# Decoder layer with routed experts on one core: the first half's expert choice moved ahead of the last group's lag mixing, the last chunk's gathers counted by sequence

### What is the reference?

```python
x = x + attention(layernorm(x))                       # 16 heads, causal, rotary
h = layernorm(x)                                      # second sublayer, 16 heads of 8 features
Q, K, V = h @ wq, ctx @ wk, ctx @ wv
corr = irfft(rfft(Q) * conj(rfft(K)))                 # along the 128 tokens
top_vals, top_idx = top_k(corr, 4); w = softmax(top_vals)
out = sum_i w[i] * roll(V, top_idx[i])                # roll within the 8 features of a head
x = x + out @ wo
xf = layernorm(x)                                     # third sublayer
gates = softmax(xf @ router_w)                        # 14 routed experts
top_v, top_i = top_k(gates, 2)                        # normalised weights of the two chosen
x = x + sum_k top_v[k] * expert[top_i[k]](xf) + shared_0(xf) + shared_1(xf)
# expert(h) = silu((h * rsqrt(mean(h*h)) * rms_w) @ W1) @ W2, hidden width 256
```

### What does the change do?

VectorE's order around the first half's choice was `top_lags(7)`, `mix_lags(7)`, `choose(0)`, `add_crossed(6)` with its statistics, `plan(0)`, `add_crossed(7)` with its statistics. It becomes `top_lags(7)`, `choose(0)`, `mix_lags(7)`, `plan(0)`, `add_crossed(6)`, `add_crossed(7)`, and then the statistics of groups 4 to 7 together (those of groups 4 and 5 were taken with their additions too). TensorE does the shared experts' first product and `rank(0)` ahead of `turn_mix(7)`, and ScalarE the matching activations ahead of `copy_mix(7)`. TensorE's 45 tile offsets are read by two register loads instead of three. The gathers go sequence by sequence, both experts of one sequence after another; in the last chunk each sequence has a semaphore of its own, and VectorE waits for and combines one sequence at a time.

```diff
--- before.py
+++ after.py
@@ -266,7 +266,8 @@
         tile_turned, tile_copied = sem("tile_turned"), sem("tile_copied")
         tile_multiplied, tile_activated = sem("tile_multiplied"), sem("tile_activated")
         gathered_a = sem("gathered_a")
-        gathered_b = [sem(f"gathered_b_{c}") for c in range(CHUNKS)]
+        gathered_b = [sem(f"gathered_b_{c}") for c in range(CHUNKS - 1)]
+        gathered_last = [sem(f"gathered_last_{n}") for n in range(G)]
         combined, w1_split, tile_hi = sem("combined"), sem("w1_split"), sem("tile_hi")
         X_PIECES = 4
         x_loaded = [sem(f"x_loaded_{n}") for n in range(X_PIECES)]
@@ -498,14 +499,14 @@
                     if half == 1:
 
                         pool.wait_ge(combined, (c + 1) * TOP_K * G)
-                    for k in range(TOP_K):
-                        for n in range(G):
+                    for n in range(G):
+                        for k in range(TOP_K):
                             b = half * HALF + c * G + n
                             m = (c * TOP_K + k) * G + n
                             nc.gpsimd.indirect_dma_start(
                                 out=back[:, m * E:(m + 1) * E], out_offset=None, in_=y_rows[half],
                                 in_offset=bass.IndirectOffsetOnAxis(ap=dest[:, k, b:b + 1], axis=0))\
-                                .then_inc(gathered_b[c] if half == 1 else gathered_a, 16)
+                                .then_inc(gathered_a if half == 0 else gathered_b[c] if c < CHUNKS - 1 else gathered_last[n], 16)
                     if half == 0:
                         pool.wait_ge(gathered_a, 16 * TOP_K * G * (c + 1))
 
@@ -748,8 +749,8 @@
             exp_tops(GROUPS - 1)
 
             copy_ctx(GROUPS - 1)
+            shared_silu(0)
             copy_mix(GROUPS - 1)
-            shared_silu(0)
             copy_values(GROUPS - 1)
             w1_flat = w1_sb.rearrange("p n f -> p (n f)")[:, 0:W1_COLS]
             act.wait_ge(w1_ready, 4)
@@ -1014,6 +1015,9 @@
                 dve.wait_ge(crossed, g + 1)
                 xg = xs[:, tokens(g)]
                 nc.vector.tensor_tensor(xg, xg, bank(7), ALU.add).then_inc(residual2, 1)
+
+            def crossed_stats(g):
+
                 dve.wait_ge(residual2, g + 1)
                 for b in range(g * G, (g + 1) * G):
                     nc.vector.bn_stats(bn[:, b, :], xs[:, b * E:(b + 1) * E]).then_inc(stats3, 1)
@@ -1171,6 +1175,8 @@
                     scale_even(0)
                 if s >= 3:
                     add_crossed(s - 3)
+                    if s - 3 < HALF_GROUPS:
+                        crossed_stats(s - 3)
                 if s == 1:
                     for b in range(B - G, B):
                         add_heads(b)
@@ -1187,11 +1193,13 @@
             add_crossed(GROUPS - 3)
             shift_logits(0)
             top_lags(GROUPS - 1)
+            choose(0)
             mix_lags(GROUPS - 1)
-            choose(0)
+            plan(0)
             add_crossed(GROUPS - 2)
-            plan(0)
             add_crossed(GROUPS - 1)
+            for g in range(HALF_GROUPS, GROUPS):
+                crossed_stats(g)
             half_moments(1)
             scales3(1)
             scale_even(1)
@@ -1230,6 +1238,12 @@
                 nc.vector.scalar_tensor_tensor(xb, back[:, bass.ds(m * E, E)],
                                                best_n[:].rearrange("p b k -> p (b k)")[:, bass.ds(b * TOP_K + k, 1)],
                                                xb, ALU.mult, ALU.add).then_inc(combined, 1)
+
+            def combine_last(k, b, m):
+
+                xb = xs[:, b * E:(b + 1) * E]
+                nc.vector.scalar_tensor_tensor(xb, back[:, m * E:(m + 1) * E], best_n[:, b, k:k + 1], xb,
+                                               ALU.mult, ALU.add).then_inc(combined, 1)
 
             dve.wait_ge(shared_added, EARLY)
             for k in range(TURN):
@@ -1259,9 +1273,18 @@
                 if c >= EARLY - HALF_GROUPS:
                     add_shared(HALF_GROUPS + c, 4 + c % 2)
                     dve.wait_ge(shared_added, HALF_GROUPS + c + 1)
-                dve.wait_ge(gathered_b[c], 16 * TOP_K * G)
-                for k in range(TOP_K * G):
-                    combine((CHUNKS + c) * TOP_K * G + k, k % G, k // G, HALF + c * G + k % G, c * TOP_K * G + k)
+                if c < CHUNKS - 1:
+                    dve.wait_ge(gathered_b[c], 16 * TOP_K * G)
+                    for k in range(TOP_K * G):
+                        combine((CHUNKS + c) * TOP_K * G + k, k % G, k // G, HALF + c * G + k % G, c * TOP_K * G + k)
+                else:
+                    for n in range(G):
+                        dve.wait_ge(gathered_last[n], 16 * TOP_K)
+                        for k in range(TOP_K):
+                            done, b, m = (CHUNKS + c) * TOP_K * G + n * TOP_K, HALF + c * G + n, (c * TOP_K + k) * G + n
+                            if k == 1:
+                                dve.wait_ge(combined, done + 1)
+                            combine_last(k, b, m)
 
         @block.tensor
         def _(pe):
@@ -1634,8 +1657,9 @@
             def load_experts():
 
                 pe.wait_ge(plan_ready, 1)
-                for n in range(0, TILES, TILES // 3):
-                    pe.reg_load(pairs[n:n + TILES // 3], w_offset[0:1, n:n + TILES // 3])
+                first = TILES // 2
+                pe.reg_load(pairs[:first], w_offset[0:1, 0:first])
+                pe.reg_load(pairs[first:], w_offset[0:1, first:])
 
             turn_spec(0)
             project_heads(B - G)
@@ -1674,13 +1698,13 @@
 
             project_ctx(GROUPS - 1)
             cross(GROUPS - 2)
-            pe.wait_ge(mixT_ready, GROUPS - 1)
-            turn_mix(GROUPS - 1)
             pe.wait_ge(w1_ready, 4)
             pe.wait_ge(xrT_ready, HALF_GROUPS)
             pe.wait_ge(logits_shifted, 1)
             shared_hidden(0)
             rank(0)
+            pe.wait_ge(mixT_ready, GROUPS - 1)
+            turn_mix(GROUPS - 1)
             project_values(GROUPS - 1)
             cross(GROUPS - 1)
```

### What did one profiled run look like?

How to read it: one execution, slowest core, us unless ns; L and a number is a source line. 1 busy time by engine, 2 the same in 40 slices (tenths; PEclk the granted TensorE clock), 3 DMA queues, 4 the chain that set the end, 5 groups by cost and what they waited for, 6 DMA issues and landing times.

```text
span 749.7 us, 25605 instructions
## 1 busy us (share of the span) xinstructions
PE 649.7 (87%) x9669; PEld 556.1 (74%) x9669; DVE 534.9 (71%) x1622; ACT 453.9 (61%) x1667; POOL 435.7 (58%) x401
## 2 busy tenths in 40 slices
PE   2668899999999999999987788968871899999995
PEld 1456788888888888888876586746571799999764
DVE  5968788888888888888794238788953566688233
ACT  3248887877878878778786736774720344444331
POOL 2644866776766767667663214632377770356474
PEclk9978999999999999999999999999965799999998
DMA  8970000000000000000000070000011453455322
GB/s 265 267 228 3 3 3 3 3 3 3 3 3 3 4 3 3 3 2 4 3 3 3 7 219 2 1 2 1 18 50 50 137 158 111 125 148 145 105 78 77
DMA packets 58613, 42.27 MB, mean 56 GB/s; under 512 B 5882, under 2 KB 53762, under 8 KB 58500
## 3 DMA queue, kind: packets, MB, share of 16 engines
q1 hardware_dynamic: 53952, 31.17, 14.3%
q0 software_dynamic: 4096, 8.40, 3.8%
q10 hardware_dynamic: 452, 1.13, 0.4%
HBM read 22.59 MB, written 18.09 MB: 54 GB/s over the span
## 4 chain that ended last, share of the span: by engine, by line
PE 65%; DVE 11%; POOL 9%; issue 7%; ACT 5%; DMA 2%; POOLq 0%; SPq 0%; DVEq 0%; ACTq 0%
PE banks L1341 8%; PE banks L1384 5%; PE banks L1739 5%; POOL x_rows L488 4%; PE banks L1356 4%; PE banks L1296 4%; PE banks L1399 4%; PE banks L1298 3%; PE banks L1297 3%; PE banks L1734 3%; PE banks L1364 3%; PE banks L1722 3%; PE banks L1407 2%; PE banks L1323 2%; POOL arena_c L505 2%
## 5 line engine op out<-in xcount | busy, mean ns | idle before, releaser
L561 ACT ACTIVATE arena_b<-banks,negmax 128x128 f32<-128x128 f32 (+1 forms) x512 | 168.9, 368 | 4.9 <-DVE negmax L915 4.9
L408 POOL TENSOR_TENSOR arena_a<-arena_a 128x1024 f32<-128x1024 f32 x64 | 152.8, 2389 | 30.3 <-DVE arena_a L899 30.3
L414 POOL TENSOR_TENSOR arena_b<-arena_b,rsums 128x384 f32<-128x384 f32 x128 | 103.5, 830 | 101.1 <-DVE rsums L925 101.1
L899 DVE TENSOR_TENSOR arena_a<-banks,tabs 128x1024 f32<-128x1024 f32 x128 | 150.4, 1214 | 4.2 <-PE banks L1298 3.9
L561 ACT ACTIVATION_READ_ACCUMULATOR arena_b<-banks,negmax 128x1 f32 x512 | 120.1, 235 | 0.0
L571 ACT ACTIVATE arena_b<-banks 128x384 f32<-128x384 f32 x128 | 57.0, 500 | 74.2 <-PE banks L1384 73.9
L505 POOL DMA_INDIRECT arena_c<-y_rows,dest x64 | 61.1, 954 | 61.4 <-DMA y_rows<-arena_a 37.2
L769 ACT ACTIVATE arena_a<-banks 128x256 f32<-128x256 f32 x90 | 34.6, 385 | 91.1 <-PE banks L1739 60.9
L488 POOL DMA_INDIRECT x_rows<-arena_c,dest x64 | 65.2, 1018 | 31.4 <-issue 19.2
L1341 PE MATMUL banks<-wo_sb,arena_c 128*128 128x128 f32 x512 | 66.9, 287 | 5.9 <-ACT arena_c L579 2.4
L1341 PEld LDWEIGHTS banks<-wo_sb,arena_c 128*128 128x128 f32 x512 | 62.3, 199 | 10.7 <-issue 8.2
(11 more groups left out here) (203 smaller groups left out, 1600.8 us busy)
## 6 DMA issues: line engine op xcount, KB each, us to landing
x_rows<-zeros SPq DMA_DIRECT2D x2, 2880.0 KB, 17.1
arena_a<-x_rows SPq DMA_DIRECT2D x30, 192.0 KB
y_rows<-arena_a SPq DMA_DIRECT2D x30, 192.0 KB
xs<-in_x SPq DMA_DIRECT2D x4, 512.0 KB, 11.9
arena_b<-in_w SPq DMA_DIRECT2D x1, 2048.0 KB, 9.5
out_x<-xs SPq DMA_DIRECT2D x8, 256.0 KB, 2.4
x_rows<-arena_c,dest POOLq DMA_INDIRECT x64, 2.2
arena_c<-y_rows,dest POOLq DMA_INDIRECT x64, 2.5
```

Source lines behind the costliest of these rows:

```text
L408: nc.gpsimd.tensor_tensor(qkT[:, s % 2, a], parts[:, m % 2, 0], parts[:, m % 2, 1], ALU.add).then_inc(rope_done, 1)
L414: nc.gpsimd.tensor_tensor(blocks, blocks, rsums[:, t % 2, a].unsqueeze(2).broadcast_to([P, BLOCKS, HT]), ALU.mult)\
L561: last = nc.scalar.activation(probs[:, t % 2, a, stretch(n)], bank(S_BANK + a)[:, stretch(n)], ACT.Exp, bias=negmax[:, a, n:n + 1], accum_ ...
L899: nc.vector.tensor_tensor(parts[:, m % 2].rearrange("p u h (n t) -> p (u h) n t", t=2 * T)[:, two], raw.unsqueeze(1).broadcast_to([P, 2, G ...
```

### How long did it take before?

| what | value |
|---|---|
| median of three runs | 751.87 us |
| the profiled execution's own time | 751.57 us |
| its span in the profile | 749.7 us |
| PE busy | 649.7 us (87%) |
| DVE busy | 534.9 us (71%) |
| ACT busy | 453.9 us (61%) |
| POOL busy | 435.7 us (58%) |
| chain that ended last, by engine | PE 65%, DVE 11%, POOL 9%, issue 7%, ACT 5%, DMA 2% |

### What did the forecast say?

The chain of waits was taken to run through VectorE's path to the first half's plan and the combinations after the last gather: 751.87 - 1.5 - 1.5 = 748.9 us, range 747.3 to 751.0 us.

### What happened to the run time?

The edit hardly moved the run time (+0.23%).

The changed kernel takes 753.15 us (median of 22 runs, 751.79 to 756.25) against 751.67 us of the kernel before (22 runs beside them, 749.86 to 755.08). The ratio is 1.0023, with a 95% interval of 1.0013 to 1.0033: slower by 1.7 us (1.0 to 2.5). The prediction was 748.9 us.

The account below looks back on a forecast made before the run.

Parts of the forecast that it names:

- the later tile plan would cost nothing: Second half's tile plan: moves from 569.99 to about 575 us, still 6 us ahead of the first tile, no loss.
- strongest rival: Before TensorE's first tile: offset reads take up to 12.5 us, 4.8 us delay arrives, 755.2 us; slower given 0.06.
- The lateness of the plan: Second half on VectorE: last addition about 2.2 us later, twelve more statistics 2.6 us; 4.8 us of delay.
- The first term: VectorE before the first half's plan: choice ahead of mixing starts plan, scatters and tiles about 1.5 us earlier.
- The second term: VectorE after the last gather: two combinations remain instead of eight, about 0.7 us instead of 2.19, 1.5 us less.

### Why was the prediction wrong?

The forecast was 1.5 us faster by an earlier first tile, 1.5 us faster at the end, and no loss from a later second half. Measured was 1.7 us slower.

**The main cause.** The step that failed was that the later tile plan would cost nothing. TensorE can't start its tiles before it has read the 45 tile offsets into registers, and that takes 8.37 us from the moment the plan is written (7.85 to 8.37 in four traces). The plan of both halves came at 576.75 instead of 569.99 us. So the rows of the first tile had landed at 581.59, and TensorE started only at 585.12, 3.53 us later, and 2.58 us later than before the change. (Two more traces with the same order put the first tile at 583.13 and 585.38, so by traces the delay is 0.6 to 3.1 us; the timed loss is 1.7.) The forecast saw TensorE idle for 12.5 us between the plan and the first tile and took those for slack; only their end was released by the rows, and most of them was register reading, which the profile doesn't count as busy. The prediction named this way as its strongest rival, and priced it with the full 12.5 us, at 755.2 us; its true size was two thirds of that. With only 22 offsets read, the changed kernel's first tile started 0.14 us after the rows, and its ratio to the kernel before went from 1.0023 to 0.9982 (0.9970 to 0.9995), a gain of 3.1 us. In the kernel before, the same edit changed nothing (0.9999, 0.9982 to 1.0016). These two runs are the test. The size can be laid out as follows, though not tested by it, since the terms come from the same traces: with three loads the reads took 9.66 us in the changed kernel, so in the kernel before they were over near 569.99 + 9.66 = 579.65, an estimate, 2.89 us ahead of the first tile. The plan came 6.76 us later; 2.89 us of that fell into the slack and 1.29 us came back by the third load saved, which leaves 2.58 us.

**The lateness of the plan** was forecast as 4.8 us and was 6.76. The statistics cost VectorE about what was said: 3.19 us for sixteen instead of 0.87 for four, 2.3 us where 2.6 were forecast. The last addition came 4.7 us later instead of 2.2. TensorE computes group 7's values only after the addition of group 6, which had moved behind the first plan, and by then its granted clock was 0.5 (1.2 GHz) where it had been 1.0 (2.4 GHz); it had fallen behind 3.45 us of idling for the choice, and 2.79 us of idling for the addition followed. The values took 2.05 us instead of 1.10 and their crossing 2.07 instead of 1.16. The late addition weighs more than the statistics. Counted from the first half's choice, the plan was written after 41.63 us before the change and after 50.12 us with it. With the statistics back behind their additions it was 49.54 us, only 0.6 us less and inside the 48.7 to 50.3 us of the five traces with the changed order, as ScalarE then waited for TensorE's shared product; the first tile came at 582.84, held by TensorE's stream for 2.40 us. With the addition of group 6 ahead of the plan as well it was 46.04 us, and the first tile, at 582.75, was released by the rows. These two ran at 1.0013 (0.9997 to 1.0029) and 1.0008 (0.9992 to 1.0024): the traces show the mechanism, while the timed runs can't tell either from the kernel before, nor from the changed one.

**The first term**, 1.5 us by exchanging choice and mixing, was right where it was measured from: the plan started 1.55 us earlier. But only 0.65 us reached the landing of the scatters (579.09 instead of 579.74). One operation of the plan took 0.78 us instead of 0.17, beside GpSimd's spreading of the mixing row (528.61 to 529.67), so the first half's indices were only 0.95 us earlier. The rest went as one scatter took 3.94 instead of 3.67 us beside VectorE's subtraction of w1's weights; a scatter is hit in every order tried here, and the loss is larger the sooner after the subtraction's start that scatter begins. Even this 0.65 us was worth nothing, since the first tile no longer waited for the rows.

**The second term**, 1.5 us at the end, brought nothing. First, not two combinations were left after the last gather, but a train that VectorE was still working through: it starts only when TensorE's last product has been added, and takes 2.69 us in four waited pairs instead of 2.19. The last combination ended 0.95 us earlier. Second, the last combination doesn't set the end. In ten traces the span ends 9.0 to 9.1 us after GpSimd's last gather starts, with the old end and the new, while the last combination ends 4.1 to 5.8 us before the span does. With TensorE's last product 1.8 us shorter that distance stayed at 9.1 us; with one gather left out it stayed at 9.0, while the distance from TensorE's last product fell from 12.4 to 11.3 us. So the end moves with GpSimd's last gather and not with TensorE's last product; one trace of each run says so. Whether it is GpSimd's own stream or the queue of its gathers, and what happens in the 8 us behind the last of them, stays open.

**What is left open.** The profiled execution of the changed kernel is 2.5 us above its median, and 1.54 us of its span lie in the tile stage. In part TensorE's clock rose later there: counted from the first tile's start it was granted 0.50 in the first 4 us and 0.56 in the next 4, where before it was 0.50 and 0.72. The stage varies by 3.0 us among the traces, and which of that belongs to the change isn't settled.

### What carries over to other kernels?

A wait of an engine ends with the last of what it needs: before work is moved into "idle" time, find out what the engine does there that isn't counted as busy, above all reads of computed values into registers, and take the slack from the end of those. When the order on one engine is changed, follow every product that moves back with it to the engine that waits for it, and price that engine's work at the clock it will have after the longer idling. Before the last step of a kernel is shortened, check that the end of the span keeps a fixed distance to it and not to another engine's stream. Two traces showed here that the last combination doesn't set the end (it came 4.3 us ahead of the end in one and 5.3 us in the other); to tell GpSimd's part from TensorE's took a run for each.

### What did the runs show of the hardware?

- Reading 45 values from SBUF into TensorE's registers took 7.9 to 8.4 us from the plan in two loads (four traces) and 9.66 us in three (one trace), so one load more cost 1.3 to 1.8 us. By the difference a value costs about 0.1 us, an estimate ((8.37 - 2 x 1.29) / 45 = 0.13, (7.85 - 2 x 1.81) / 45 = 0.09). The Trainium skill, "Runtime: NRT & Kernel Launch", section "Instruction fetch mechanics", gives about 200 ns a register for loads of registers from device memory. No run here reads from there; 8.37 / 45 = 0.19 us with two loads from SBUF is of that size.
- A long subtraction of VectorE with both inputs in SBUF (128x3584, 3.9 us) stopped GpSimd's indirect scatters in all ten traces: the scatter that began under it took 3.6 to 4.5 us instead of 0.97, and ended 0.84 to 0.85 us after the subtraction each time; the one that had begun just before it took its 0.97 us (in the traces before and after). The Trainium skill, "SBUF — State Buffer", section "SBUF: two separate sides", says that GpSimd shares a pair of ports as an exclusive lock with VectorE's operations that work in a two-port mode or, where the GpSimd operation reads SBUF, have two SBUF inputs. The traces agree, the scatter reading its indices and rows from SBUF, and in the other direction too: a 128x224 product of VectorE with two SBUF inputs took 0.76 us in the kernel before, beside a GpSimd product, and 0.39 us in the changed kernel, without it. An operation of 0.17 us on 14 columns with one SBUF input took 0.78 us beside the same product after the change; in which mode it works no run shows. Since the same 3.9 us operation falls among the scatters in every order tried here, a gain upstream arrives cut by up to 0.8 us.
- The program ends 9.0 to 9.1 us after the start of GpSimd's last indirect gather in all ten traces, though its rows have landed after 2.5 us. SyncE's wait for TensorE's queue there, as the profile names it, was not set by TensorE's work: 1.8 us less of it moved nothing.
